# Offsets fetched a group ahead on TensorE, and the attention's table written score columns first, one direction after the other

### What is the reference?

```python
def _attention_aggregate(h_proj, sender, receiver, attn_vec, num_nodes):
    h_sender = h_proj[sender]
    h_receiver = h_proj[receiver]
    e = jnp.einsum('ehd,hd->eh', h_sender, attn_vec[:, :HD]) + jnp.einsum('ehd,hd->eh', h_receiver, attn_vec[:, HD:])
    e = jax.nn.leaky_relu(e, NEG_SLOPE)
    e_max = jax.ops.segment_max(e, receiver, num_segments=num_nodes)
    alpha = jnp.exp(e - e_max[receiver])
    alpha_sum = jax.ops.segment_sum(alpha, receiver, num_segments=num_nodes)
    alpha = alpha / (alpha_sum[receiver] + EPS_SOFTMAX)
    msg = h_sender * alpha[..., None]
    return jax.ops.segment_sum(msg, receiver, num_segments=num_nodes)
...
h_proj = (h @ W).reshape(n, H, HD)
h_self = h @ W_self
h_in = _attention_aggregate(h_proj, src, dst, a_in, n)
h_out = _attention_aggregate(h_proj, dst, src, a_out, n)
combined = h_self + h_in.reshape(n, -1) + h_out.reshape(n, -1) + bias
```

### Which lines change?

`load_row` and `load_tiles` go; TensorE holds two sets of eight registers in each of the two loops and loads the set of the next group inside the present one. The last trip of each loop is unrolled, so that nothing is loaded past the end. The table is written per direction, scores first; VectorE signals the scores of each direction and unpacks `order0` before it copies the projection; the gathers of a direction wait for that direction's table, and the first `keep`, which overwrites `h`, waits for the second table. `FLYING` is 4 before and after.

```diff
-        def load_row(t, row, least, most):
-
-            regs = [t.alloc_register(f"off{j}_{nc.next_id()}") for j in range(GROUP)]
-            t.load(regs, row)
+        def register_sets(t):
+
+            return [[t.alloc_register(f"off{k}_{j}_{nc.next_id()}") for j in range(GROUP)] for k in range(2)]
+
+        def values(t, regs, least, most):
             return [t.snap(g, min_val=least, max_val=most) for g in regs]
...
-            with t.Fori(0, GR[1] // RING_S) as i:
+            regs = register_sets(t)
+
+            def group(i, s, following):
+                g = RING_S * i + s
+                turn = values(t, regs[s], 1, BQ * BANK * (BANDS - 1) + CELLS)
+                t.wait_ge(src_ready, g + 1)
+                for j in range(GROUP):
+                    t.wait_ge(slot_free, turn[j] & 63)
+                    t.wait_ge(dst_ready, g * GROUP + j + 1)
+                    for b in range(BQ):
+                        w = BW // BQ
+                        last = add_to(t, PS[:, bass.ds((turn[j] & (BQ * BANK)) + b * BANK, w)], oh_s[s][:, :, j],
+                                      oh_d[j % RING_D][:, b * w:(b + 1) * w])
+                    last.then_inc(chunk_done, 1)
+                    if following and j == GROUP // 2:
+                        t.load(regs[1 - s], cell_turn[:, bass.ds((g + 1) * GROUP, GROUP)])
+
+            t.load(regs[0], cell_turn[:, 0:GROUP])
+            with t.Fori(0, GR[1] // RING_S - 1) as i:
                 for s in range(RING_S):
...
+                    group(i, s, True)
+            for s in range(RING_S):
+                group(GR[1] // RING_S - 1, s, s < RING_S - 1)
...
                 if n == 0:
                     p.wait_ge(order0_ready, 1)
-                    for name in ("att0", "att1"):
-                        p.wait_ge(table[name], 32)
+                if n in (0, GR[0]):
+                    p.wait_ge(table[f"att{d}"], 32)
...
             def keep(n):
                 d, b = int(n >= GR[0]), n % RING1
                 g = (n - GB[d]) * GROUP
+                if n == 0:
+                    p.wait_ge(table["att1"], 32)
...
-            with t.Fori(0, LP[d]) as i:
+            regs = register_sets(t)
+
+            def fetch(k, g):
+                t.load(regs[k], tile_off[0:1, d, bass.ds(g * GROUP, GROUP)])
+
+            def group(i, b, following):
+                n = GB[d] + RING2 * i + b
+                tiles = values(t, regs[b % 2], 0, TILES - 1)
+                t.wait_ge(scaled_ready, n + 2)
+                for j in range(GROUP):
+                    s = (b % 2) * GROUP + j
+                    add_to(t, PS[:, bass.ds(tiles[j] * P, P)], OH[:, s, :], ring2[:, b, j, 0:D])
+                if following:
+                    fetch(1 - b % 2, RING2 * i + b + 1)
+                t.wait_ge(oh_cast, n + 1)
+                for j in range(GROUP):
+                    at = bass.ds(tiles[j] * (SPLIT * HEADS) + DEG_COL, SPLIT * HEADS)
+                    last = add_to(t, PS[:, at], OHw[:, b % 2, j, :], exs[:, b % 2, j, :])
+                last.then_inc(weighed, 1)
+
+            fetch(0, 0)
+            with t.Fori(0, LP[d] - 1) as i:
                 for b in range(RING2):
...
+                    group(i, b, True)
+            for b in range(RING2):
+                group(LP[d] - 1, b, b < RING2 - 1)
...
-            sp.wait_ge(proj_ready, 1)
-            sp.wait_ge(parts_ready, 1)
             for d in range(2):
                 rows = T_att[d].rearrange("(t p) f -> p t f", p=P)
+                sp.wait_ge(parts_ready, d + 1)
+                sp.dma_start(rows[:, :, D:], parts[:, d, :, :]).then_inc(table[f"att{d}"], 16)
+                sp.wait_ge(proj_ready, 1)
                 sp.dma_start(rows[:, :, 0:D], h[:, :, :]).then_inc(table[f"att{d}"], 16)
-                sp.dma_start(rows[:, :, D:], parts[:, d, :, :]).then_inc(table[f"att{d}"], 16)
...
-            v.nop().then_inc(parts_ready, 1)
-            v.wait_ge(proj_summed, 1)
-            v.tensor_copy(h[:, :, :], ps3).then_inc(proj_ready, 1)
+                v.nop().then_inc(parts_ready, 1)
+                if d == 0:
+                    v.wait_ge(order0_here, 16)
+                    k0 = idx[:, 0, 0:CH[0]]
+                    dve_link(v.tensor_scalar(k0, back_i, 255, None, ALU.bitwise_and))
+                    dve_link(v.tensor_scalar(key[:, 0, 0:CH[0]], k0, -1.0, None, ALU.add))
+                    v.tensor_scalar(k0, back_i, 8, None, ALU.arith_shift_right).then_inc(order0_ready, 1)
+                    v.wait_ge(proj_summed, 1)
+                    v.tensor_copy(h[:, :, :], ps3).then_inc(proj_ready, 1)
```

More of the change, by code:

```diff
@@ L537, in add_to @@
             return t.matmul(where, lhsT, rhs, start=False, stop=True, skip_group_check=True)
-        def load_row(t, row, least, most):
-            regs = [t.alloc_register(f"off{j}_{nc.next_id()}") for j in range(GROUP)]
-            t.load(regs, row)
+        def register_sets(t):
+            return [[t.alloc_register(f"off{k}_{j}_{nc.next_id()}") for j in range(GROUP)] for k in range(2)]
+        def values(t, regs, least, most):
             return [t.snap(g, min_val=least, max_val=most) for g in regs]
-        def load_tiles(t, d, c):
-            return load_row(t, tile_off[0:1, d, c], 0, TILES - 1)
         def slot(s):
@@ L589, in build_pe @@
                 clear_bank(t, k)
-            with t.Fori(0, GR[1] // RING_S) as i:
-                for s in range(RING_S):
[L592 to L603, removed]
+            regs = register_sets(t)
[15 more added lines that the diff above has]
+            with t.Fori(0, GR[1] // RING_S - 1) as i:
+                for s in range(RING_S):
+                    group(i, s, True)
+            for s in range(RING_S):
+                group(GR[1] // RING_S - 1, s, s < RING_S - 1)
         def build_act(a):
@@ L1390, in weighted_pe @@
             clear_psum(t)
-            with t.Fori(0, LP[d]) as i:
-                for b in range(RING2):
[L1393 to L1404, removed]
+            regs = register_sets(t)
[17 more added lines that the diff above has]
+            with t.Fori(0, LP[d] - 1) as i:
+                for b in range(RING2):
+                    group(i, b, True)
+            for b in range(RING2):
+                group(LP[d] - 1, b, b < RING2 - 1)
             t.wait_ge(weighed, RING2 + GB[d] + GR[d])
@@ L1574, in _ @@
             v.nop().then_inc(self_ready, 1)
[L1575 to L1579, removed]
             v.tensor_copy(figures, iota[:, 0:BASE])
```

### What does the profiler show before the change?

The page is one execution under the profiler, slowest core; times in us unless marked ns, Lnnn a source line. Parts: engine busy times, 40 slices in busy tenths (PEclk is TensorE's granted clock), DMA queues, the critical chain, the costliest instruction groups (busy, mean ns, idle before and its releaser), DMA issues.

```text
span 3375.7 us, 46741 instructions
## 1 busy us (share of the span) xinstructions
PE 2190.7 (65%) x12603; PEld 1296.6 (38%) x12659; DVE 2277.1 (67%) x3122; ACT 835.0 (25%) x1389; POOL 1657.2 (49%) x1455
## 2 busy tenths in 40 slices
PE   0488877777895989994963444434566665528562
PEld 0233455554452455542442111111456611118562
DVE  8999888898549720055132544444986799979777
ACT  0099433332001110022000111111344322206341
POOL 7400133332057777777104777777876777710000
PEclk9799999999997999997975555565569999955897
DMA  2000011110443524400725434435358733530452
GB/s 71 0 0 0 30 44 44 44 44 34 159 124 98 147 65 99 84 1 1 170 45 97 115 111 111 117 110 108 85 165 264 233 111 110 98 33 0 150 177 74
DMA packets 195115, 301.52 MB, mean 89 GB/s; under 512 B 120540, under 2 KB 133818, under 8 KB 194922
## 3 DMA queue, kind: packets, MB, share of 16 engines
q1 hardware_dynamic: 138986, 175.88, 16.7%
q0 software_dynamic: 40512, 62.87, 10.8%
q10 hardware_dynamic: 15552, 61.94, 6.0%
HBM read 191.65 MB, written 88.01 MB: 83 GB/s over the span
## 4 chain that ended last, share of the span: by engine, by line
PE 35%; POOL 19%; DVE 17%; issue 17%; DMA 6%; ACT 5%; ACTq 1%; DVEq 0%; SPq 0%; POOLq 0%; PEldq 0%
POOL arena L1304 19%; PE PS L537 11%; PE PS L698 9%; PE PS L883 6%; DMA arena<-T_att,idx 5%; ACT arena L513 4%; DVE arena L558 4%; PE PS L972 3%; PE PS L475 2%; PE PS L959 1%; DVE arena L1195 1%; DVE arena L373 1%; DVE arena L489 1%; DVE arena L566 1%; DMA T_att<-parts 1%
## 5 line engine op out<-in xcount | busy, mean ns | idle before, releaser
L1304 POOL DMA_INDIRECT arena<-T_att,idx x864 | 845.9, 979 | 323.1 <-issue 229.1
L537 PE MATMUL PS<-arena 128*128 128x400 f16 (+2 forms) x4320 | 780.6, 332 | 270.4 <-issue 112.1
L1139 DVE TENSOR_REDUCE arena<-PS 128x1024 f32 (+1 forms) x432 | 502.6, 1212 | 334.3 <-PE PS L1106 334.0
L537 PEld LDWEIGHTS PS<-arena 128*128 128x128 f16 (+2 forms) x4320 | 528.2, 158 | 513.6 <-issue 350.9
L1477 POOL DMA_INDIRECT order<-arena x400 | 514.2, 1285 | 249.4 <-issue 249.4
L558 DVE TENSOR_SCALAR arena<-arena 128x1600 f16<-128x1600 f16 x448 | 392.3, 919 | 63.1 <-PE PS L537 59.0
L1106 PE MATMUL PS<-arena,pick 128*128 128x512 bf16 x812 | 319.1, 493 | 154.1 <-DVE arena L1139 140.2
L698 PE MATMUL PS<-arena 128*128 128x512 f16 (+1 forms) x1575 | 318.1, 361 | 95.4 <-issue 82.1
L632 POOL TENSOR_TENSOR rdeg<-rdeg,arena 128x1600 f32<-128x1600 f32 x48 | 160.7, 3348 | 311.8 <-ACT arena L616 311.8
L1095 PE MATMUL PS<-ident_b,score_buf 128*32 128x128 bf16 x864 | 90.4, 268 | 314.8 <-ACT score_buf L1068 305.2
L698 PEld LDWEIGHTS PS<-arena 128*128 128x128 bf16 x1575 | 147.9, 99 | 261.6 <-issue 110.2
(11 more groups left out here) (258 smaller groups left out, 2781.0 us busy)
## 6 DMA issues: line engine op xcount, KB each, us to landing
spill<-arena SPq DMA_DIRECT2D x108, 560.0 KB, 2.9
arena<-spill ACTq DMA_DIRECT2D x108, 560.0 KB, 3.8
arena<-A SPq DMA_DIRECT2D x50, 800.0 KB, 4.6
A<-arena SPq DMA_DIRECT2D x50, 400.0 KB, 2.4
arena<-A SPq DMA_DIRECT2D x50, 400.0 KB, 3.3
arena<-T_att,idx POOLq DMA_INDIRECT x864, 2.6
order<-arena POOLq DMA_INDIRECT x400
T_att<-h SPq DMA_DIRECT2D x2, 1600.0 KB, 13.9
```

The lines of the kernel that those rows point to most:

```text
L537: return t.matmul(where, lhsT, rhs, start=False, stop=True, skip_group_check=True)
L1139: v.tensor_reduce(cmax[d][:, u:u + 2, bass.ds(i * SLOTS + half * GROUP + q // 2 * QUAD, QUAD)], PS[:, u * BANK:(u + 2) * BANK].rearrange(" ...
L1304: p.indirect_dma_start(out=ring1[:, b, j, :], out_offset=None, in_=T_att[d][:, :], in_offset=bass.IndirectOffsetOnAxis(ap=idx[:, d, k:k + ...
```

### What were the times without the change?

| what | value |
|---|---|
| time, median of 3 | 3366.75 us |
| the profiled execution, its time | 3377.51 us |
| its span | 3375.7 us |
| busy: TensorE, VectorE, ScalarE, GpSimd | 65%, 67%, 25%, 49% |
| chain that ended last: GpSimd L1304 (gathers) | 19% |
| the same: TensorE L537 (adding matmuls of both loops) | 11% |
| the same: DMA of the gathers | 5% |
| the same: "issue" | 17% |
| gathers, L1304 | x864, 979 ns mean, first at 1813.13 us, last at 2976.4 us |
| table transfers, median to landing: features, scores | 13.9 us, 16.1 us |

### What happened to the run time?

About level: a run takes 0.46% less time than it did.

The kernel after takes 3348.66 us (median of 5 runs, 3347.43 to 3353.2) against 3366.34 us before in the same comparison (5 runs): ratio 0.9954, 95% interval 0.9943 to 0.9964. That is 17.7 us faster; 68 us were forecast, and the range ended at 3340.

What follows compares the result with a forecast made beforehand. The prediction took three places to set the end: build, table with its gathers, and direction 1's weighted sum, which VectorE would then bound. 30 + 14 + 24 = 68 us, from 3366.75 to about 3299 us, range 3266 to 3340.

Steps and rivals of the forecast that it cites:

- The step that failed: Direction 1's weighted sum: TensorE's 53.8 us idle before groups would be covered by queued matmuls; 24 us gained.
- The 2.7 us a group of the prediction: Direction 1's weighted sum: VectorE would bound the loop, each group falling from 3.15 to 2.7 us.
- strongest way to the other side: Both loops: loads hold TensorE's sequencer anywhere; gathers also stall; end near 3375 us; slower had chance 0.03.
- a loss at the table: Gathers: waiting for table 1 before the first copy of scores stalls them by more than the early start gave.
- its term at half of the 59.0 us: Build: loads moved into the previous group cover half of VectorE's 59.0 us wait for TensorE; 30 us gained.
- 14 us were forecast: Table: scores of direction 0 go earlier, first gather waits for two transfers, not four, starting near 1799; 14 us.
- worth nothing: Weighted sum of direction 0: shorter, but its end hidden behind gathers still running; no gain, apart from contention.

Runs made afterwards that it cites:

- its repeat: The changed kernel with each load of the next group written twice in a row, one of the two dropped when built; 3345.09 us.

### Why was the prediction wrong?

The main cause of the measured outcome, 17.7 us faster where 68 were forecast: moving TensorE's register loads did not take them off TensorE's instruction stream, so the last weighted sum gained nothing (181.2 us before, 182.0 us after, 24 us forecast) and the build a third of what was forecast (10.5 us of 30). What was gained came from the table and the build: with the table's part alone the kernel ran 11.0 us faster, with the registers' part alone 5.5 us. (The stages of the two profiled executions give 10.5 us for the build and 14.0 us for the table, less 0.8 us in the last weighted sum: 6 us more than the 17.7 us of the medians. The long stretch of gathers between those stages was 1132 to 1146 us in the nine profiled executions, so sums over stages are no closer than that.)

The step that failed was the reading of the idle time in front of each group. In the last weighted sum TensorE stood still 0.95 us before each group with its data there, 53.8 us in all, and the prediction took this for the delay of a load that matmuls already queued would cover. After the change the gap is 0.18 to 0.23 us, and the eight narrow matmuls behind the wide ones take 1.06 us instead of 0.35. The trace's records of TensorE's register instructions show why: the sequencer, which feeds TensorE its instructions, has to do, for every group, one load and the issue of 16 matmuls (eight wide ones, which the trace records as 16, and eight narrow ones) whose places are worked out from registers, one after the other. In one group of the changed kernel that is 0.78 us for the load, 1.01 and 1.10 us for the matmuls and 0.23 us for the next values, one behind the other without a gap, and 3.13 us from group to group. (One group in four also has the loop's branch and takes some 3.5 us, which makes 3.25 us on average.) Before, the sequencer ran ahead during the 2.05 us of wide matmuls and then stood at the load; after, it spends that lead on the load and issues the narrow matmuls at its own pace, 133 ns each. The sum is the same. Three runs agree: with the loads left out of the loop the stage took 146.2 us, and with the loads in place but the narrow matmuls at fixed places 143.5 us, against 182.0 us; with each load split in two it took 195.3 us. The 2.7 us a group of the prediction was right as the pace that VectorE would set (2.61 us measured without loads); what stood in the way of it was misread. The prediction had this as its strongest way to the other side, a load that holds the sequencer wherever it stands, but put the end near 3375 us: it joined to it a loss at the table that didn't come, and did not see that the build could still gain.

The Trainium skill, page "DMA: Bandwidth & Descriptors", section "Latency and other measured facts", gives a `tensor_load` a floor of about 600 ns. Here the record of a load of eight registers is 0.59 us long, which agrees with that figure, and leaving it out saved 0.64 us a group (35.8 us over 56). But a load of four registers took 0.33 us and one of a single register 0.30 us, so by these traces 600 ns is no floor.

The build. The forecast put its term at half of the 59.0 us in which VectorE waits for TensorE there, 30 us, and the term measured 10.5 us. It had put those waits down to the loads, about 1 us a group, but they are 101 waits in 56 groups, so not all of them stand at a group's start. 36.4 us of them are left, and of the 22.6 us won VectorE gave some back: its two groups of one-hot instructions are busy 438.6 us in place of 430.5 us. A one-hot of 1600 columns takes 0.63 us alone and up to 3.6 us when GpSimd adds a finished cell at the same moment. One such pair before the change, GpSimd's row and then VectorE's:

```profile
406.15 3.77 POOL L632 TENSOR_TENSOR rdeg<-rdeg,arena 128x1600 f32<-128x1600 f32 x1 [6.61 <-ACT arena L616]
...
406.75 3.60 DVE arena L558
```

Before and after the change alike, each of GpSimd's 48 additions meets such an instruction, and what the instructions that are met take beyond their time alone adds up to 134 us before and 135 us after. So these meetings are a large part of the stage, but they don't explain the 8 us, which stay open; no run took GpSimd's work away. The Trainium skill, page "SBUF — State Buffer", section "Terms", describes the port pair that VectorE and GpSimd share as locked for a whole instruction, the loser being blocked; the pair of rows agrees. The load, now behind the fifth chunk's matmuls, still leaves a pause of 0.66 us, 0.92 us when it was split in two, and the stage grew by 4.5 us with the split, so the build's gain was cut for the same reason as the weighted sum's. But the second load lengthens TensorE's instruction stream in the build by 0.27 us a group (0.77 us around the load with one, 1.04 us with two, medians), 15 us over the 56 groups, and only 4.5 us of it reach the build's end: there a good part of a load is covered. How much of the gain is the load's place, and how much the clock (below), the runs don't separate.

The table, written scores first and one direction after the other. 14 us were forecast. The first gather starts 17.6 us earlier against the read of `order0`, the first copy of scores 14.0 us; with this part alone the first copy came 12.5 us earlier against that read, and the time fell by 11.0 us (interval of the ratio 0.9956 to 0.9981, which is 6 to 15 us). This step held, in place and in size. The wait for the second table ahead of the first copy did not hurt; what the early start cost is one gather that takes 8.5 us to land among the table's remaining transfers, and 3.43 us of waiting behind it.

The weighted sum of direction 0 was called worth nothing, and the changed kernel can't contradict that, since the stage hardly changed (176.9 to 172.4 us). The two runs that shortened it to 137 and 143 us, the one without loads and the one with fixed places, saved 36 to 39 us in the last stage and only 27 us in all, set against the changed kernel's 3348.66 us; against the kernel before, each in its own comparison, they are 49.1 and 49.6 us faster where the change gave 17.7 us, so 31 to 32 us. In these two runs the time from the first copy of scores to the last gather was 1143.4 and 1145.6 us, against 1135.5 us in the changed kernel and 1132.0 us in its repeat. Rows fetched back faster while gathers run would explain that, but it is not shown: the kernel before had 1143.5 us there, and the runs of the table alone and of the registers alone, made beside those two, 1138.8 and 1141.9 us, all without any such shortening.

### What carries over to other kernels?

Before moving a load or a wait into the shadow of queued work, count what the engine's instruction stream does in one turn of the loop: if loads, address work and issue together fill the period, then moving any of them only moves the gap, and the sign of it is an engine that becomes "busier" with the same instructions in the same time. Then the way is to take instructions off that stream: here either no load or fixed addresses for half the matmuls freed 36 to 39 us in one stage of 182. Splitting a table write so that its consumers' first piece goes first let the gathers wait for two transfers instead of four, which was worth 11.0 us here; what overwrites the source then has to wait for the rest.

### What did the runs show of the hardware?

TensorE's clock in the build depended on how the loop was laid out. At 360 to 840 us the granted clock was 0.94 before and with the table alone, and 0.98 to 0.99 with the register sets. Kernel before, windows of 2 us (columns as above, the granted clock third from the end), with TensorE's timeline around them:

```profile
410.00:412.00 2.00, 1.42 (x5) 0.89 (x6) 1.99 (x4) 0.00 (x0) 0.00 (x0) 0.71 0.00 0
412.00:414.00 2.00, 2.00 (x7) 1.00 (x6) 1.19 (x2) 0.00 (x0) 0.00 (x0) 0.50 0.00 0
```

```profile
404.82 3.67 PE L537 MATMUL PS<-arena 128*128 128x400 f16 x18
410.58 7.32 PE L537 MATMUL PS<-arena 128*128 128x400 f16 x32 [2.09 <-DVE arena L558]
```

The changed kernel at the same place:

```profile
410.00:412.00 2.00, 1.28 (x7) 0.98 (x8) 2.00 (x4) 0.00 (x0) 0.06 (x1) 1.00 0.00 0
412.00:414.00 2.00, 2.00 (x12) 1.23 (x10) 1.86 (x4) 0.00 (x0) 0.00 (x0) 1.00 0.00 0
```

```profile
406.91 2.46 PE L537 MATMUL PS<-arena 128*128 128x400 f16 x12 [0.68 <-DVE arena L555]
410.72 4.13 PE L537 MATMUL PS<-arena 128*128 128x400 f16 x20 [1.35 <-DVE arena L555]
```

Before, the clock is at its lower level (0.5 of full speed, 1.2 GHz) for a few microseconds after a stop of 2.09 us; after, at this place, the same work is cut by stops of 0.68 and 1.35 us and the clock stays at 2.4 GHz. In 2 us at the lower level 7 matmuls ran, in 2 us at the upper one 12. Over the whole build the lower level was granted for 55 us in all before and for 14 us after. The changed kernel's clock fell there as well, once behind a stop of 1.61 us:

```profile
622.48 0.90 PE L537 MATMUL PS<-arena 128*128 128x400 f16 x4 [1.61 <-DVE arena L555]
...
624.00:626.00 2.00, 1.95 (x6) 1.09 (x7) 1.27 (x3) 0.00 (x0) 0.00 (x0) 0.50 0.00 0
```

Part of the 10 us that the build gained may thus be clock and not fetch; no run held one fixed and moved the other.

The other surprise is the price of a register load on TensorE, 0.30 us for one register, 0.33 us for four and 0.59 us for eight by the traces' records, and of a matmul with a place from registers: the narrow ones are issued every 133 ns, where they start 25 ns apart when they were issued ahead.
